# Block sums laid out feature first, and seven of 21 block copies issued by ScalarE's queue

## What was changed

The tile of sums is now [125, features, 126 nodes] instead of [125, 126 nodes, features]: the 126 values that one product reads lie side by side, where they stood 64 (last stage: 32) values apart; ScalarE's copy reads the bank in steps of 64 (32) values and writes runs of 6. Of a section's 21 block copies in the middle stage SyncE's queue issues 14, and ScalarE's queue issues seven at the start of a loop round, ahead of its other work on the section. SyncE waits for both counts before it loads the slots. A small store of the inverse degrees now shares one semaphore with the copies.

```diff
-def pad_blocks(nc, sp, k, s, edges_dram, slots_dram, copied):
+def pad_blocks(nc, sp, k, s, edges_dram, slots_dram, copied, b0=0, b1=BPC):
 
     c = sp.value_load(k.walk[0:1, 0, bass.ds(s, 1)], min_val=0, max_val=NC)
     layer = sp.value_load(k.walk[0:1, 1, bass.ds(s, 1)], min_val=0, max_val=(E // P + 1) * P)
     _, firsts = nc.values_load_multi_w_load_instructions(
-        k.starts[0:1, bass.ds(c * BPC, BPC)], engines=[sp.engine], min_val=0, max_val=MAXD * DROWS)
-    for b, first in enumerate(firsts):
+        k.starts[0:1, bass.ds(c * BPC + b0, b1 - b0)], engines=[sp.engine], min_val=0, max_val=MAXD * DROWS)
+    for b, first in enumerate(firsts, b0):
         sp.dma_start(slots_dram[bass.ds(s * SROWS, SROWS), :].rearrange("(p b) w -> b p w", b=BPC)[b, :, :],
                      edges_dram[bass.ds(first + layer, P), :]).then_inc(copied, 16)
 
...
-    t.sums = sb("sums", [K, CN, fi])
+    t.sums = sb("sums", [K, fi, CN])
...
             def pad(s):
-                pad_blocks(nc, sp, k, s, edges_dram, slots_dram, copied)
+                pad_blocks(nc, sp, k, s, edges_dram, slots_dram, copied, 0, SP_BLOCKS)
...
             def padded(s):
-                sp.wait_ge(copied, s * (BPC * 16))
+                sp.wait_ge(copied, s * (SP_BLOCKS * 16))
                 sp.nop(nofuse=True)
+                sp.wait_ge(act_copied, s * ((BPC - SP_BLOCKS) * 16))
+                sp.nop(nofuse=True)
...
+            def pad(s):
+                pad_blocks(nc, act, k, s, edges_dram, slots_dram, act_copied, SP_BLOCKS, BPC)
...
-                        nc.scalar.copy(t.sums[:, b * NB:(b + 1) * NB, :].rearrange("k n f -> k (n f)"),
-                                       bank[b % 3][0:K, 0:NB * HID]).then_inc(sum_set, 1)
+                        nc.scalar.copy(t.sums[:, :, b * NB:(b + 1) * NB],
+                                       bank[b % 3][0:K, 0:NB * HID].rearrange("k (n f) -> k f n", n=NB)).then_inc(sum_set, 1)
...
             with act.Fori(1, pairs) as s:
+                pad(s + 1)
                 next_drows(s, s)
                 convolve(s, False)
+            pad(pairs + 1)
             next_drows(pairs, 0)
...
             with act.Fori(1, halves) as i:
+                pad(i + pairs + 1)
                 next_drows(i + pairs, i)
...
-                    last = nc.tensor.matmul(bank[3][at:at + HID, 0:CN], k.w[0:K, i, :], t.sums[:, :, i],
+                    last = nc.tensor.matmul(bank[3][at:at + HID, 0:CN], k.w[0:K, i, :], t.sums[:, i, :],
                                             start=(i < 2), stop=(i >= HID - 2))
```

More of the change, by code:

```diff
@@ L1312, in build_mid @@
         gacc_set = sem("gacc_set")
-        inv_out = sem("inv_out")
         gacc_clear = sem("gacc_clear")
         copied = sem("mid_copied")
+        act_copied = sem("mid_act_copied")
+        SP_BLOCKS = 14
         EW = BPC * 2 * HEADS
@@ L1343, in pad @@
             def pad(s):
-                pad_blocks(nc, sp, k, s, edges_dram, slots_dram, copied)
+                pad_blocks(nc, sp, k, s, edges_dram, slots_dram, copied, 0, SP_BLOCKS)
             def padded(s):
-                sp.wait_ge(copied, s * (BPC * 16))
+                sp.wait_ge(copied, s * (SP_BLOCKS * 16))
                 sp.nop(nofuse=True)
-            sp.sem_inc(copied, BPC * 16)
+                sp.wait_ge(act_copied, s * ((BPC - SP_BLOCKS) * 16))
+                sp.nop(nofuse=True)
+            sp.sem_inc(copied, SP_BLOCKS * 16 - 16)
+            sp.sem_inc(act_copied, (BPC - SP_BLOCKS) * 16)
             next_slots(1)
@@ L1353, in _ @@
             sp.dma_start(inv_dram.rearrange("(c p) -> p c", p=CN), k.inv_deg[:, :],
-                         allow_slow_non_contiguous=True).then_inc(inv_out, 16)
+                         allow_slow_non_contiguous=True).then_inc(copied, 16)
             with sp.Fori(2, pairs) as s:
@@ L1363, in _ @@
                 pad(s + 1)
-            sp.wait_ge(copied, sections * (BPC * 16))
-            sp.nop(nofuse=True)
+            padded(sections)
             next_slots(sections)
@@ L1370, in _ @@
             sp.nop(nofuse=True)
-            sp.wait_ge(inv_out, 16)
         @block.gpsimd
@@ L2099, in section @@
                             act.wait_ge(out_done, s)
-                        nc.scalar.copy(t.sums[:, b * NB:(b + 1) * NB, :].rearrange("k n f -> k (n f)"),
-                                       bank[b % 3][0:K, 0:NB * FEAT]).then_inc(sum_set, 1)
+                        nc.scalar.copy(t.sums[:, :, b * NB:(b + 1) * NB],
+                                       bank[b % 3][0:K, 0:NB * FEAT].rearrange("k (n f) -> k f n", n=NB)).then_inc(sum_set, 1)
                     if g == 0:
@@ L2143, in section @@
                     at = i % 4 * FEAT
-                    last = nc.tensor.matmul(bank[3][at:at + FEAT, 0:CN], wt[:, i, :], t.sums[:, :, i],
+                    last = nc.tensor.matmul(bank[3][at:at + FEAT, 0:CN], wt[:, i, :], t.sums[:, i, :],
                                             start=(i < 4), stop=(i >= FEAT - 4))
```

## What the kernel has to compute

```python
def spline_conv(x, row, col, basis, idx, W, b):
    N = x.shape[0]
    Fout = W.shape[2]
    z = jnp.einsum('ni,kio->nko', x, W).reshape(N * K, Fout)
    gathered = z[col[:, None] * K + idx]
    msg = jnp.einsum('es,eso->eo', basis, gathered)
    out = jax.ops.segment_sum(msg, row, num_segments=N)
    deg = jax.ops.segment_sum(jnp.ones_like(msg[:, 0]), row, num_segments=N)
    return out / jnp.maximum(deg, 1.0)[:, None] + b
```

## Where the time went without the edit

| what | before |
|---|---|
| median of 3 runs | 2996.87 us (2994.08 to 3000.17) |
| profiled execution | 3000.2 us, its span 2998.4 us |
| PE busy | 1886.4 us (63%) |
| VectorE (DVE) busy | 1773.0 us (59%) |
| ScalarE (ACT) busy | 591.5 us (20%) |
| GpSimd (POOL) busy | 1913.2 us (64%) |
| products of the middle stage | start between 1299.7 and 2146.1 us of the span |
| products of the last stage | start between 2323.8 and 2981.0 us of the span |

### Its profile

The page is one execution under the profiler, slowest core; times in us unless marked ns, Lnnn a source line. Parts: engine busy times, 40 slices in busy tenths (PEclk is TensorE's granted clock), DMA queues, the critical chain, the costliest instruction groups (busy, mean ns, idle before and its releaser), DMA issues. The chain is left out here.

```text
span 2998.4 us, 50351 instructions
## 1 busy us (share of the span) xinstructions
PE 1886.4 (63%) x13294; PEld 1406.5 (47%) x13294; DVE 1773.0 (59%) x5870; ACT 591.5 (20%) x1584; POOL 1913.2 (64%) x1908
## 2 busy tenths in 40 slices
PE   5401000137665665389999999999892666666666
PEld 5301000136554555255555566666662455555555
DVE  6887666714444444466666666666365666666664
ACT  1000000001111111123332233322112222222221
POOL 0177777766777777786666566666004777777773
PEclk9999999997777777599999999999855887778777
DMA  4642222001000000122222222222101111111111
GB/s 141 223 120 81 81 81 81 3 5 46 18 17 17 17 16 16 38 49 50 48 58 48 45 48 46 47 46 47 43 1 16 17 18 18 18 17 18 18 18 14
DMA packets 194792, 130.99 MB, mean 44 GB/s; under 512 B 136212, under 2 KB 169891, under 8 KB 194533
## 3 DMA queue, kind: packets, MB, share of 16 engines
q1 hardware_dynamic: 127502, 71.60, 9.1%
q0 software_dynamic: 59744, 36.22, 7.8%
q10 hardware_dynamic: 7476, 22.46, 2.3%
HBM read 102.39 MB, written 30.61 MB: 44 GB/s over the span
## 5 line engine op out<-in xcount | busy, mean ns | idle before, releaser
L1384 POOL DMA_INDIRECT mid_rows<-h1rows,next_index x525 | 538.1, 1025 | 303.6 <-issue 158.8
L2070 POOL DMA_INDIRECT last_rows<-node,next_index x525 | 518.1, 987 | 284.7 <-issue 278.3
L476 POOL DMA_INDIRECT edges<-rec,srow x392 | 400.5, 1022 | 256.3 <-issue 128.9
L1010 POOL DMA_INDIRECT drows<-load,posd x425 | 438.7, 1032 | 141.9 <-issue 120.1
L1475 PE MATMUL mid_bank<-mid_sums,w 125*64 125x126 f32 x3200 | 458.4, 472 | 7.4 <-ACT mid_sums L1434 7.4
L2132 PE MATMUL last_bank<-last_mixed,last_bas 128*125 128x192 f32 x1050 | 292.9, 454 | 246.2 <-DVEq L2210 246.2
L2132 PEld LDWEIGHTS last_bank<-last_mixed,last_bas 128*125 128x125 f32 x1050 | 261.3, 273 | 276.8 <-issue 248.8
L1464 PE MATMUL mid_bank<-mid_mixed,mid_bas 128*125 128x384 f32 x1050 | 354.2, 494 | 37.8 <-DVEq L1569 37.8
L1475 PEld LDWEIGHTS mid_bank<-mid_sums,w 125*64 125x64 f32 x3200 | 289.7, 164 | 169.6 <-ACT mid_sums L1434 15.4
L1434 ACT COPY mid_sums<-mid_bank 125x384 f32<-125x384 f32 x525 | 251.6, 479 | 322.8 <-PE mid_bank L1464 317.7
L533 PE MATMUL sort_bank<-pg_hi,hist 75*128 75x7 bf16 x784 | 43.7, 168 | 393.0 <-DVEq L719 393.0
(11 more groups left out here) (341 smaller groups left out, 2475.9 us busy)
## 6 DMA issues: line engine op xcount, KB each, us to landing
blkrow<-key_rows SPq DMA_DIRECT2D x28, 896.0 KB
drow<-drows ACTq DMA_DIRECT2D x26, 798.0 KB
lorow<-key_rows SPq DMA_DIRECT2D x28, 525.0 KB
drows<-empty_d SPq DMA_DIRECT2D x1, 10773.0 KB, 63.8
slots<-edges SPq DMA_DIRECT2D x546, 4.0 KB
mid_rows<-h1rows,next_index POOLq DMA_INDIRECT x525
last_rows<-node,next_index POOLq DMA_INDIRECT x525, 2.4
drows<-load,posd POOLq DMA_INDIRECT x425, 2.2
```

The lines of the kernel that those rows point to most:

```text
L476: nc.gpsimd.indirect_dma_start(edges_dram[:, :], bass.IndirectOffsetOnAxis(ap=srow[h][:, t:t + 1], axis=0), rec[h][:, t, :], None, bounds_ ...
L1010: nc.gpsimd.indirect_dma_start(drows_dram[:, :], bass.IndirectOffsetOnAxis(ap=posd[g][:, b:b + 1], axis=0), load[g][:, b, :], None, bounds ...
L1384: nc.gpsimd.indirect_dma_start(rows[g][:, b, :], None, h1_dram[:, :], bass.IndirectOffsetOnAxis(ap=t.index[g][:, b:b + 1], axis=0)).then_i ...
L2070: nc.gpsimd.indirect_dma_start(rows[g][:, b, :], None, node3_dram[:, :], bass.IndirectOffsetOnAxis(ap=t.index[g][:, b:b + 1], axis=0)).the ...
```

## A guess before measuring

TensorE was taken to bound the middle stage, GpSimd's gathers the last. 25 sections x 4.6 us = 115 us, less some 10 us for gathers or a late index: 2997 - 105, about 2892 us, range 2868 to 2960.

## On the chip

Run time went down by 1.8%.

The changed kernel takes 2940.17 us (median of 4 runs, 2937.02 to 2944.16) against 2995.47 us of the kernel before in the same comparison: a ratio of 0.9815, 95% interval 0.9803 to 0.9828, or 55 us less. The forecast was 2892 us: the direction came true, and about half of the size.

The account below looks back on a forecast made before the run.

Parts of the forecast that it names:

- the 0.30 us between gathers: Both stages: added to each of GpSimd's 21 gathers, giving 27.8 us a section in the middle stage, 27 in the last.
- the rate of the contiguous block sums: Middle stage, TensorE: 0.85 ns a column, so 126 contiguous columns take 108 ns a pass instead of 143.
- the step: Middle-stage products: the 256-byte step was read as costing 35 ns a pass, 4.6 us a section over 128 passes.
- GpSimd's 27.8 us: Middle stage: GpSimd's 21 gathers need 27.8 us a section, just below the 29.0 us expected.
- 29.0 us for the section: Middle stage: the section of 33.54 us loses 4.6 us on contiguous products and ends near 29.0 us.
- SyncE's 21 issues at their 17.8 us: Middle stage: SyncE's 21 copy issues take 17.80 us a section; the 14 it keeps take some 12.
- The seven fall into ScalarE's idle time: Middle stage: seven moved issues, some 6 us, fit ScalarE's idle 18.42 us, which shrinks to about 14.
- the danger: Middle stage: ScalarE's jumping copy doubles to 0.96 us, costing 6.3 us a section, kernel near 3040 us; slower had chance 0.09.
- The copy read in steps of seven values: An existing copy reading a bank in such steps took 0.32 us for 196 values, taken as no sign of a surcharge.
- the saving on products: Middle stage: contiguous products save 4.6 us a section, 115 us over 25 sections.

## Afterwards

### Why the prediction had the direction right and the size wrong

The main cause of the gain is the layout: with each product's 126 values side by side, the 64 products of a section fall from 18.3 to 7.1 us, and the layout alone, with every copy on SyncE's queue, brings the kernel from about 2994 to 2889.4 us. The main cause that the change as a whole stops at 2940.2 us is the other half of it, the seven copies on ScalarE's queue: with the old layout they change nothing (2993.7 us), with the new one they cost 51 us (48 by the ratios to the kernel before, good to some 6 us).

- **Which stage, and which bound.** The forecast read the middle stage of the kernel before as bound by TensorE and the last by GpSimd's gathers. Both held, though the 0.30 us between gathers was read off the middle stage's row: the last stage's gives 278.3 / 525 = 0.53. Its sections are 27.2 us apart before and after, as forecast, though its products fell from 138.8 to 49.5 us of busy time.
- **What a product costs.** The forecast took the rate of the contiguous block sums, 0.85 ns a column, and so 108 ns a pass in place of 143, 4.6 us a section. This term was mis-sized: a pass came to 55 ns and the saving to 11.2 us. The rate itself was right. With the products filling one half of the bank's partitions and then the other, a pass took 107 ns. The forecast overlooked that the code takes turns between the halves and that passes then run two at a time, already before the change: 143 ns was half of a pair's 284 ns, not the time of a pass. Contiguous data brought the pair to 108 ns, so that the step cost some 176 ns and not 35. The Trainium skill says on its page "TensorE: Matmul & The Clock Gate", part 3 on packing small matmuls, that matmuls in different tiles of the array, set by the rows of the inputs and the columns of the output, run at the same time; the 55 against 107 ns here agree. On the cost of steps, the Trainium skill's page "SBUF — State Buffer", section on the DMA port swizzle, says that accesses which change the 16-byte line each time pay a penalty; a pair of passes at 284 ns in steps of 256 bytes against 108 in steps of 4 agrees with that. How long a pass in steps takes without its neighbour no run here tells.
- **What limits the section then.** The forecast had GpSimd's 27.8 us as the nearest floor and 29.0 us for the section. It came to 32.8 us, and here the forecast failed in kind. It also took SyncE's 21 issues at their 17.8 us alone: with register loads and landing the whole round of 21 is 30.8 us, and with all copies on SyncE's queue that, and not GpSimd's gathers, is what limits the section. "The seven fall into ScalarE's idle time" was true and of no help: ScalarE was idle, but what it issues there is waited for. From its last sum copy on, one thing follows another: 4.8 us of register loads, seven issues in 5.7 us, 1.9 us until SyncE sees them landed and loads the slots, 3.6 us until these are there. Only then come ScalarE's index copy and, behind it in program order, the sum copies that free TensorE's banks. SyncE stood 10.3 us a section at the wait for those seven copies. With 18.3 us of products the chain was hidden; with 7.1 it was not, and TensorE stood for some 7 us, in the first half of the stage for the banks and in the second for the one-hots, whose data ScalarE loads behind the seven copies. Copying one section ahead took the landing and the load of the slots out of the chain, 11.1 us in place of 15.7 on average in the first half, and gave 17 of the 51 us back (2923.0 us).
- **The clock.** The forecast did not have it at all. TensorE's granted clock was 1.00 over the middle stage before and 0.88 after: after the 7.3 us of idle time it comes back at half speed, the lower of its levels, 1.2 and 2.4 GHz (a pass of block sums every 0.64 us in place of 0.32). With 60 useless products put into that gap the granted clock was 1.00 again and the kernel took 2906.3 us, 34 us less than the changed one; with the products slowed to 13.7 us a section it took 2905.6 us. In the first half of the stage a section of these three kernels is the chain through ScalarE, 15.7 us, and the block sums behind it, 16.3 us at the low clock and 14.0 at the full one. With the clock kept, the split still costs 16 to 17 us over the layout alone.
- **Not a sum of two costs.** Where SyncE issued all copies, slower products raised the clock from 0.91 to 0.99 and left the time at 2889.5 us. There SyncE's own round of 30.8 us sets the pace, which TensorE's speed does not touch. The 51 us of the split are therefore not two prices side by side: the split puts ScalarE's chain ahead of TensorE's block sums in one loop, and only in that loop does the low clock cost anything.
- **What the forecast had named as the danger.** ScalarE's copy with its jumps did not double: 490 ns against 479. The copy read in steps of seven values had been a fair sign.
- **A right number for the wrong reason.** The layout alone comes out at 2889 us, close to the 2892 forecast. That is luck: the saving on products was taken 2.4 times too small, and SyncE's round, which takes most of it back, was left out.

### What to carry to other kernels

Idle time of an engine is not slack: before work moves into it, follow who waits for that work and what the engine has to do behind it, here a slot load, an index copy and the copies that free the banks. When a bound stage gets much faster, redo the list of limits with every serial round of its helpers (register loads, issues, landing, next load) and not with issue time alone. Look at TensorE's granted clock after the change: a gap of some 7 us was paid twice, once as a wait and once in slower work behind it, where that work lay in the loop that set the pace; where SyncE's round set it, the same low clock cost nothing. Measure such a round over many sections: one taken alone was 28.6 us, the mean 30.8.

### What the runs showed of the hardware

- Two float32 passes of 64 output partitions each, in different halves and with contiguous data, start 7 ns apart and took 55 ns a pass against 107 for one half at a time (126 columns). In steps of 256 bytes they start 7 ns apart too, and the pair took 284 ns. In the last stage, with four groups of 32, 1600 passes took 49.5 us of busy time, 31 ns a pass; before, in steps of 128 bytes, 138.8 us, 87 ns.
- ScalarE read a bank in steps of 64 values and wrote runs of six at 490 ns for 384 values, 11 ns more than the contiguous copy.
- Filling TensorE's gap with products of no use made the kernel 34 us faster, with the chain through ScalarE as long as before (15.7 us) and the block sums behind it 2.3 us shorter a section, at a granted clock of 1.00 against 0.88 over the stage.
- Issuing a copy takes the sequencer about 0.8 us (21 in 17.6 to 17.8, seven in 5.7). The register loads ahead of them, on SyncE with the load of the slots, take 11.9 us in three rounds of four and 9.1 in the fourth for 21 copies; ScalarE's took 4.8 us for seven in the section shown. What makes the difference of 2.9 us is open. The Trainium skill, page "DMA: Bandwidth & Descriptors", section "Issuing engines are not separate DMA queues", says that issuing from several engines saves only the time to initiate a transfer. The runs agree: SyncE's issues fell from 17.6 to 11.6 us a section, and with the old layout the kernel's time did not change. They also show that even this saving can be worth less than what waits behind it.
